# Two-layer graph attention: the row deviations of layer 1 on ScalarE in place of VectorE

**Trace summary.** The page is one execution under the profiler, slowest core; times in us unless marked ns, Lnnn a source line. Parts: engine busy times, 40 slices in busy tenths (PEclk is TensorE's granted clock), DMA queues, the critical chain, the costliest instruction groups (busy, mean ns, idle before and its releaser), DMA issues.

```text
span 210.7 us, 5970 instructions; the slowest of 8 cores (207.3 to 210.7 us)
## 1 busy us (share of the span) xinstructions
PE 192.1 (91%) x1944; PEld 163.0 (77%) x1944; DVE 179.8 (85%) x578; ACT 164.2 (78%) x512; POOL 172.4 (82%) x178
## 2 busy tenths in 40 slices
PE   7795998788999999899999999999999899699994
PEld 7695897677799876687888877897889588567953
DVE  1383999999979997999999999999998999746782
ACT  2575799999797985799779996799859793898550
POOL 1318979999999999999999999998998968874920
PEclk9999699999999999999999999999999999969999
DMA  5899930385659700598039601970079206970022
GB/s 138 229 287 166 186 135 0 88 187 135 185 114 207 193 1 3 150 248 219 0 97 256 152 2 32 247 223 5 0 188 239 79 0 175 242 235 5 0 75 75
DMA packets 14110, 27.38 MB, mean 130 GB/s; under 512 B 2304, under 2 KB 10496, under 8 KB 14080
## 3 DMA queue, kind: packets, MB, share of 16 engines
q1 hardware_dynamic: 14080, 27.01, 50.1%
HBM read 8.13 MB, written 1.57 MB: 46 GB/s over the span
## 4 chain that ended last, share of the span: by engine, by line
PE 40%; DVE 22%; SPq 13%; issue 10%; DMA 7%; ACT 6%; DVEq 0%; ACTq 0%
PE values_bank L1103 10%; SPq L409 9%; PE misc_bank L1186 8%; DVE neg L836 8%; PE misc_bank L1211 6%; DVE blocks L863 5%; DMA moved<-w0o 5%; PE misc_bank L1231 4%; ACT prob L662 4%; PE score_bank L1047 3%; DMA moved<-blocks 3%; PE misc_bank L1151 2%; PE misc_bank L1235 2%; DVE qk L807 2%; SPq L355 2%
## 5 line engine op out<-in xcount | busy, mean ns | idle before, releaser
L662 ACT ACTIVATE prob<-neg,guard 128x256 f32<-128x256 f32 x192 | 95.1, 500 | 1.0 <-DVE blocks L863 0.9
L836 DVE CUSTOM_DVE_ANT_0 neg<-score_bank,bias 128x256 f32<-128x256 f32 x192 | 70.1, 415 | 6.1 <-PE score_bank L1047 4.2
L491 POOL TENSOR_TENSOR half<-neg 128x512 f32<-128x512 f32 x48 | 61.5, 1293 | 2.9 <-DVE guard L836 1.1
L863 DVE STREAM_TRANSPOSE blocks<-prob 128x1024 f32<-128x1024 f32 x33 | 39.7, 1221 | 1.6 <-ACT prob L662 1.6
L662 ACT ACTIVATION_READ_ACCUMULATOR prob<-neg,guard 128x1 f32 x192 | 36.9, 192 | 0.0
L500 POOL TENSOR_TENSOR half<-half 128x512 f32<-128x512 f32 x24 | 31.1, 1296 | 0.9
L1047 PE MATMUL score_bank<-qk 32*128 32x256 f32 x576 | 24.7, 304 | 0.4 <-DVE guard L836 0.4
L1047 PEld LDWEIGHTS score_bank<-qk 32*128 32x128 f32 x576 | 19.8, 194 | 5.0 <-issue 4.0
L1103 PE MATMUL values_bank<-moved,values 128*32 128x256 f32 x264 | 19.7, 399 | 1.7 <-DMA moved<-blocks 1.7
L807 DVE TENSOR_TENSOR qk<-misc_bank,qk 128x512 fp32r<-128x512 f32 x24 | 16.5, 686 | 3.7 <-ACT qk L724 3.7
L504 POOL TENSOR_TENSOR guard<-half 128x256 f32<-128x256 f32 x24 | 17.6, 735 | 1.9
(11 more groups left out here) (129 smaller groups left out, 556.4 us busy)
## 6 DMA issues: line engine op xcount, KB each, us to landing
moved<-blocks SPq DMA_DIRECT2D x80, 160.0 KB, 3.2
moved<-blocks SPq DMA_DIRECT2D x32, 128.0 KB, 2.4
rows<-x SPq DMA_DIRECT2D x4, 384.0 KB, 8.9
out<-rows SPq DMA_DIRECT2D x8, 192.0 KB, 2.4
bias<-adj SPq DMA_DIRECT2D x4, 256.0 KB, 12.0
late_staging<-w0q SPq DMA_DIRECT2D x3, 192.0 KB, 8.2
blocks<-w0v SPq DMA_DIRECT2D x1, 576.0 KB, 7.3
moved<-w0o SPq DMA_DIRECT2D x1, 576.0 KB, 9.7
```

Source lines behind the costliest of these rows:

```text
L491: nc.gpsimd.tensor_tensor(half[:, step % GROUP:step % GROUP + PAIR, :, :], n[:, :, :, 0:N // 2], n[:, :, :, N // 2:N], ALU.add).then_inc(h ...
L662: nc.scalar.activation(prob[:, (u.k * HEADS + step) % PROB, q, :], neg[:, step % NEG, q, :], ACT.Exp, scale=-1.0, bias=guard[u.k % 2][:, g ...
L836: nc.vector.tensor_tensor_reduce(out=neg[:, step % NEG, q, :], in0=score_bank[step % GROUP][:, q * N:(q + 1) * N], in1=bias[u.t][:, q, :], ...
L863: nc.vector.transpose(blocks[:, :, place:place + PLACE].rearrange("p a (b i) -> p b a i", i=HEAD), prob[:, at:at + PAIR, :, :].rearrange(" ...
```

**Timings so far.**

- time, median of 3 runs (lowest to highest): 211.75 us (210.67 to 212.67)
- the profiled execution's own time: 212.55 us
- its span, on the slowest of 8 cores: 210.7 us (cores 207.3 to 210.7)
- TensorE busy: 192.1 us (91%)
- VectorE busy: 179.8 us (85%)
- GpSimd busy: 172.4 us (82%)
- ScalarE busy: 164.2 us (78%)
- the chain that ended last, by engine: PE 40%, DVE 22%, SP's DMA queue 13%, issue 10%, DMA 7%, ACT 6%

**Reference program.**

```python
def _layernorm(x, axis=-1, eps=1e-05):
    m = jnp.mean(x, axis=axis, keepdims=True)
    v = jnp.var(x, axis=axis, keepdims=True)
    return (x - m) / jnp.sqrt(v + eps)
...
    a = jnp.einsum('bnhd,bmhd->bhnm', q, k) * SCALE + encoding_bias[:, None, :, :]
    pad_mask = jnp.all(a == 0, axis=-1)
    a = jnp.where(pad_mask[..., None], -jnp.inf, a)
    a = jax.nn.softmax(a, axis=-1)
    a = jnp.nan_to_num(a)
    o = jnp.einsum('bhnm,bmhd->bnhd', a, v).reshape(B, N, HIDDEN)
    return o @ Wo.T + bo
h = jnp.maximum(_layernorm(x, axis=-1), 0.0)
x = x + _L0_gnn_ref(h, adj, adj, ...)
h = jnp.maximum(_layernorm(x, axis=-1), 0.0)
x = x + _L1_gnn_ref(h, adj, ...)
```

**Change tried.** For the units of layer 1 (`SUMMED`), ScalarE makes the sum of each row while copying it, turns it into the negated mean, and sums the squares of the differences from it; GpSimd takes its inputs from these. VectorE's two stages return at once for those units. All five order lists are new, and the preamble of the loads too.

```diff
+SUMMED = (4, 5, 6, 7)
...
+        def summed(u):
+            return u.k in SUMMED
+        def so_far(u, per_unit, done):
+            return per_unit * sum(summed(Unit(k, UNITS)) == summed(u) for k in range(u.k)) + done
...
             def invert_deviation(u, _=0):
-                pool.wait_ge(mean_done, u.count(TILES, TILES))
+                if summed(u):
+                    pool.wait_ge(squares_done, so_far(u, TILES, TILES))
+                else:
+                    pool.wait_ge(mean_done, so_far(u, TILES, TILES))
                 pool.wait_ge(normed_done, u.count(TILES, 0))
-                nc.gpsimd.tensor_scalar(var_eps[:, :], mean_var[:, :, 1], EPS, None, ALU.add).then_inc(eps_done, 1)
+                if summed(u):
+                    nc.gpsimd.tensor_scalar(var_eps[:, :], squares[:, :], 1.0 / H, EPS, ALU.mult, ALU.add).then_inc(eps_done, 1)
+                else:
+                    nc.gpsimd.tensor_scalar(var_eps[:, :], mean_var[:, :, 1], EPS, None, ALU.add).then_inc(eps_done, 1)
...
                 for i in range(TILES):
-                    scale = nc.gpsimd.tensor_scalar(shift[:, i:i + 1], mean_var[:, i, 0:1], inv_dev[:, i:i + 1], -1.0,
-                                                    ALU.mult, ALU.mult)
+                    if summed(u):
+                        scale = nc.gpsimd.tensor_scalar(shift[:, i:i + 1], minus_mean[:, i:i + 1], inv_dev[:, i:i + 1],
+                                                        None, ALU.mult)
+                    else:
+                        scale = nc.gpsimd.tensor_scalar(shift[:, i:i + 1], mean_var[:, i, 0:1], inv_dev[:, i:i + 1],
+                                                        -1.0, ALU.mult, ALU.mult)
...
+            def sum_rows(u, i):
+                if not summed(u):
+                    return
+                act.wait_ge(result_done, Unit.of(0, u.t, UNITS).count(TILES, i + 1))
+                act.wait_ge(rowsT_ready, u.count(TILES, 0))
+                act.wait_ge(shift_done, u.count(1, 0))
+                nc.scalar.activation(normed[:, i, :], rows_of(u)[:, i, :], ACT.Copy, accum_out=row_sums[:, i:i + 1]
+                                     ).then_inc(summed_done, 1)
+            def sum_squares(u, _):
+                if not summed(u):
+                    return
+                act.wait_ge(summed_done, so_far(u, TILES, TILES))
+                nc.scalar.activation(minus_mean[:, :], row_sums[:, :], ACT.Copy, scale=-1.0 / H).then_inc(minus_mean_done, 1)
+                act.wait_ge(minus_mean_done, so_far(u, 1, 1))
+                for i in range(TILES):
+                    nc.scalar.activation(normed[:, i, :], rows_of(u)[:, i, :], ACT.Square, bias=minus_mean[:, i:i + 1],
+                                         accum_out=squares[:, i:i + 1]).then_inc(squares_done, 1)
...
             def statistics(u, i):
+                if summed(u):
+                    return
...
             def mean(u, i):
+                if summed(u):
+                    return
```

The preamble of the loads, as it is after the change (before it, the bias of graph 0 came after the rows of graph 1, and the value weights after the second third):

```diff
+                (load_rows, 0, 0), (load_bias, 0, 0), (load_third, 0, 0), (load_third, 0, 1), (load_third, 0, 2),
+                (load_third, 0, 3), (load_weights, 0, 2), (load_third, 0, 4), (load_third, 0, 5), (load_rows, 1, 0),
+                (load_weights, 0, 3), (load_rows, 2, 0), (load_bias_row, 0, 0), (load_bias_row, 0, 1),
```

The new loop of ScalarE (the loops and tails of the other engines are likewise reordered):

```diff
             for k in range(-ahead, 8):
                 for stage, role, i in (
+                    (copy_probT, late, 9), (late_weights_high, late, 0), (normalise, attend, 1),
+                    (weights_high, attend, 2), (copy_probT, late, 10), (rows_high, attend, 0), (exps, output, 0),
+                    (rows_high, attend, 1), (exps, output, 1), (exps, output, 2), (copy_probT, late, 11),
+                    (exps, output, 3), (sum_rows, project, 0), (copy_qk, attend, 0), (exps, output, 4),
+                    (sum_rows, project, 1), (exps, output, 5), (copy_qk, attend, 1), (copy_share, late, 0),
+                    (exps, output, 6), (exps, output, 7), (sum_squares, project, 0), (exps, output, 8),
+                    (copy_share, late, 1), (heads_high, late, 0), (copy_qk, attend, 2), (weights_high, attend, 3),
+                    (exps, output, 9), (heads_high, late, 1), (copy_probT, output, 8), (exps, output, 10),
+                    (exps, output, 11), (normalise, project, 0),
                 ):
```

More of the change, by code:

```diff
@@ L116, in build @@
         mean_var = sb("mean_var", [P, TILES, 2])
+        row_sums = sb("row_sums", [P, TILES])
+        minus_mean = sb("minus_mean", [P, TILES])
+        squares = sb("squares", [P, TILES])
         var_eps = sb("var_eps", [P, TILES])
@@ L198, in build @@
         mean_done = sem("mean_done")
+        summed_done = sem("summed_done")
+        minus_mean_done = sem("minus_mean_done")
+        squares_done = sem("squares_done")
         rows_low_done = sem("rows_low_done")
@@ L435, in _ @@
             for stage, k, i in (
[L436 to L440, removed]
+                (load_rows, 0, 0), (load_bias, 0, 0), (load_third, 0, 0), (load_third, 0, 1), (load_third, 0, 2),
+                (load_third, 0, 3), (load_weights, 0, 2), (load_third, 0, 4), (load_third, 0, 5), (load_rows, 1, 0),
+                (load_weights, 0, 3), (load_rows, 2, 0), (load_bias_row, 0, 0), (load_bias_row, 0, 1),
+                (load_bias, 1, 0), (load_rows, 3, 0), (load_second_bias_rows, 0, 0), (load_bias, 2, 0),
+                (load_bias, 3, 0), (load_late_weights, 0, 0), (load_second_bias_rows, 1, 0),
             ):
@@ L445, in _ @@
                 for stage, role, i in (
-                    (move_blocks, project, 0), (move_blocks, project, 1), (store, late, 0),
-                    (load_late_weights, norm, 0), (store, late, 1),
-                    (load_second_bias_rows, norm, 0),
+                    (load_late_weights, project, 0), (store, late, 1), (move_blocks, project, 0),
+                    (load_second_bias_rows, norm, 0), (move_blocks, project, 1), (store, output, 0),
                 ):
@@ L574, in _ @@
                 for stage, role, i in (
[L575 to L580, removed]
+                    (late_weights_low, attend, 1), (add_rest, project, 1), (invert_deviation, ahead, 0),
+                    (heads_low, attend, 0), (heads_low, attend, 1), (add_half, project, 4), (add_half, project, 5),
+                    (add_rest, project, 2), (weights_low, norm, 3), (add_half, norm, 0), (add_half, norm, 1),
+                    (spread_head_share, project, 0), (add_rest, norm, 0), (add_output_bias, norm, 0),
+                    (add_half, norm, 2), (add_half, norm, 3), (weights_low, ahead, 2),
+                    (late_weights_low, project, 0),
                 ):
@@ L584, in _ @@
             for stage, k, i in (
-                (add_half, 7, 3), (add_rest, 7, 1), (heads_low, 6, 0), (heads_low, 6, 1), (add_half, 7, 4),
-                (add_half, 7, 5), (add_rest, 7, 2), (add_half, 7, 2), (add_output_bias, 7, 0),
+                (add_rest, 7, 1), (heads_low, 6, 0), (heads_low, 6, 1), (add_half, 7, 2), (add_half, 7, 4),
+                (add_output_bias, 7, 0), (add_half, 7, 5), (add_rest, 7, 2), (add_half, 7, 3),
             ):
@@ L740, in _ @@
             for stage, k, i in (
-                (third_high, 0, 0), (normalise, 0, 0), (normalise, 0, 1), (rows_high, 0, 0), (third_high, 0, 1),
-                (rows_high, 0, 1), (third_high, 0, 2), (third_high, 0, 3), (third_high, 0, 4), (third_high, 0, 5),
+                (third_high, 0, 0), (third_high, 0, 1), (normalise, 0, 0), (normalise, 0, 1), (third_high, 0, 2),
+                (rows_high, 0, 0), (sum_squares, 0, 0), (sum_rows, 0, 0), (rows_high, 0, 1), (third_high, 0, 3),
+                (sum_squares, 1, 0), (weights_high, 0, 2), (sum_rows, 0, 1), (third_high, 0, 4), (third_high, 0, 5),
             ):
@@ L759, in _ @@
             for stage, k, i in (
[L760 to L764, removed]
+                (exps, 7, 0), (copy_probT, 6, 10), (exps, 7, 1), (exps, 6, 11), (exps, 7, 2), (copy_probT, 6, 11),
+                (exps, 6, 10), (exps, 7, 3), (exps, 7, 4), (copy_last, 7, 0), (exps, 7, 5), (copy_last, 7, 2),
+                (exps, 7, 6), (exps, 7, 7), (exps, 7, 8), (copy_share, 6, 0), (heads_high, 6, 0), (copy_last, 7, 4),
+                (copy_share, 6, 1), (exps, 7, 9), (exps, 7, 10), (heads_high, 6, 1), (exps, 7, 11),
+                (copy_last, 7, 6), (copy_last, 7, 8), (copy_last, 7, 9), (copy_share, 7, 0), (copy_last, 7, 10),
                 (copy_last, 7, 11), (copy_share, 7, 1), (heads_high, 7, 0), (heads_high, 7, 1),
@@ L782, in mean @@
             def mean(u, i):
-                dve.wait_ge(stats_done, u.count(TILES, i + 1))
+                if summed(u):
+                    return
+                dve.wait_ge(stats_done, so_far(u, TILES, i + 1))
                 dve.wait_ge(shift_done, u.count(1, 0))
@@ L990, in _ @@
             for stage, k, i in (
```

(33 more changed lines are left out.)

**Estimate beforehand.** The prediction took VectorE as the bound, with TensorE at 21.5 us a unit limiting the relief. Counting 1.5 us gained over layer 1 and nothing for the start or reordered tail, it forecast 210.2 us, range 207.5 to 213.5.

**After the run.** New time over old: 1.0195, so slower.

The kernel became slower: 215.81 and 215.83 us with the change against 211.21 us before it (median of 4), a ratio of 1.0195 with a 95% interval of 1.0122 to 1.0268. Executions in which the cores of one die were over 1% longer at a lower granted clock, or that took over 1.5% more than the fastest of the same kernel, are left out of every median time and ratio here: two of four with the change (228.2 and 227.8 us), two of four of the kernel in which GpSimd waits (217.6, which is the one profiled, and 217.8 us), one of four of the kernel with less GpSimd work (227.3 us) and one of seven of the kernel before (216.1 us). A second measurement of the changed kernel, on another occasion, gave 215.8 us and a ratio of 1.0154 (1.0107 to 1.0201). The spans of the eight cores, from a core's first instruction to its last, have a median of 212.2 us (209.1 before).

What follows compares the result with a forecast made beforehand.

Steps and rivals of the forecast that it cites:

- slower as the least likely outcome: Whole kernel: slower by over 1% had chance 0.27, against 0.40 for faster by over 1% and 0.33 for within 1%.
- the start: Loads ahead of the output weights: the same set in another order, so no time was counted for it.
- the gain of 1.5 us in the middle: Four units of layer 1: taking half the statistics off VectorE was counted as 1.5 us less in the kernel's time.
- The loads ahead of the output weights are the same set in another order, so I count nothing for the start: First loads of the kernel: reordering them was claimed to change the time by nothing.
- VectorE sets the pace, with TensorE half a microsecond behind it: From 91 to 157 us: VectorE, busy 21.51 to 22.00 us of each 22, limits the units; TensorE has 21.34 to 21.69.
- at most about 0.5 can reach the end: Each layer 1 unit: of 1.4 us taken from VectorE about 0.5 at most shortens the kernel, as TensorE stays at 21.5.
- I count 1.5 us: Over the four units of layer 1: the gain entered in the forecast, out of at most 2 us.
- The costs of the passes: ScalarE, each layer 1 unit: four added passes over 384 columns cost 2.7 to 3.6 us, the negated mean about 0.2.
- The strongest way to the other side: Layer 1: ScalarE's waits between dependent steps do not shrink, so it paces units at about 22.9 us; kernel 215 us.

Runs made afterwards that it cites:

- the kernel in which GpSimd waits: The changed kernel with one added wait: GpSimd begins the low part of layer 0's value weights after VectorE's six low parts; ratio 1.0080 to the kernel before.
- the kernel with less GpSimd work: The changed kernel with GpSimd's output bias addition cut from 384 columns to 8; 215.8 us, ratio 1.0138 to the kernel before.

**Why the prediction was wrong.**

The prediction was 210.2 us in a range of 207.5 to 213.5, with slower as the least likely outcome. The kernel takes 215.8 us. Two terms of its sum were wrong: the start, which it put at nothing, cost 2.1 us, and the gain of 1.5 us in the middle did not come.

**The main cause.** The new order of the first loads and stages makes the first unit late, and this is carried to the end. With only these put back in the old order, and everything else of the change kept, the kernel took 213.6 us, a ratio of 1.0073 (1.0044 to 1.0102) to the kernel before instead of 1.0154 (1.0107 to 1.0201); the median core lost 1.2 us to the kernel before and not 3.3. Two things happen in that start. The bias of graph 0 is loaded ahead of the weights, and the last key and query weights land 1.1 us later (14.1 and not 13.0 us). ScalarE prepares the value weights earlier, so GpSimd's 2.7 us pass over them now runs while VectorE makes its fifth low part of the weights, which takes 2.3 to 3.1 us instead of 0.56 on every core. The statistics of unit 1 stand behind it in VectorE's order, and GpSimd waits 3.25 us for them (0.09 before). With one added wait that only keeps the two passes apart the ratio was 1.0080 (1.0050 to 1.0110), and the median core was 1.0 us faster than with the change; how the rest of the 2.1 us divides between later loads and later stages stays open. So does the cause of the remaining 1.2 us of the 3.3, which come from the rest of the change.

**"The loads ahead of the output weights are the same set in another order, so I count nothing for the start": this step failed most dearly.** The output weights did land at nearly the same time (16.6 and 17.3 us), but the first unit does not wait for them alone; it waits for the weight thirds inside the set, and a different order of loads and stages there let two passes collide. Nothing counted, 2.1 us measured.

**"VectorE sets the pace, with TensorE half a microsecond behind it": this step failed too.** VectorE was busy for 22.00, 21.51 and 22.00 us of three windows of 22 us, and relieving it brought nothing that could be measured. With the statistics put back on VectorE, and the new orders kept, the kernel took 216.7 us, a ratio of 1.0182 (1.0128 to 1.0236) against 1.0154 (1.0107 to 1.0201) with the sums on ScalarE; from the end of the first unit to that of the last it took 145.2 us, against 145.0. That holds for the new orders; with the old ones the sums on ScalarE gave 229.2 us through other waits, so what the relief is worth there stays open. The Trainium skill, "Perfetto Trace Analysis", section "Identifying the Most-Contended Engine", says to optimize first the engine with the highest occupancy; by busy time that was VectorE here, and this case does not bear the rule out. The prediction counted GpSimd among the full engines, with 21.1 to 21.3 us in the first two windows, but took its bound from TensorE alone. GpSimd's gaps from 62 to 130 us add up to no more than 2.4 us and are nearly all handovers of 0.14 us or less; while each unit brings it a 2.7 us pass over late weights, it needs 23.0 us a unit before the change and 23.1 to 23.4 us with it, and not the 22 us that the prediction took for a unit.

**Of the 1.4 us a unit taken from VectorE "at most about 0.5 can reach the end", and "I count 1.5 us": wrong for the same reason.** No more than 0.2 us of it is seen. GpSimd is part of why: with its bias additions cut from about 1.0 to 0.2 us each, 1.6 us a unit, units 4 and 5 came 0.7 us faster each. It is not the whole of it, as even then the place of the statistics made no measured difference: 144.0 us from the end of the first unit to that of the last with the sums on ScalarE, 143.7 with the statistics on VectorE (215.8 and 214.8 us in all, with intervals that overlap). TensorE, busy for 21.2 to 21.6 us of 22, is the likely next limit; that is argued and not shown.

**The costs of the passes: right.** Forecast 2.7 to 3.6 us a unit on ScalarE and 0.2 for the mean; measured 3.2 us with it. VectorE lost 8 passes of 549 ns and 8 of 160 ns, as counted; its busy time fell by 4.4 us and not by 5.7, and the long low part alone adds 1.7.

**The strongest way to the other side** was named as ScalarE pacing layer 1 at 22.9 us a unit, to 215 us. That the time came out near this is chance, as it did not come about in this way: under the new orders three units of layer 1 took 68.0 us with no sums on ScalarE at all, and 68.4 with them.

Putting the sums on ScalarE while keeping the old orders of everything else gave 229.2 us, so the move needed other orders; but the move itself paid nothing, and the new orders cost the 2%.

**What to carry to other kernels.**

Before taking work off the busiest engine, lay the instructions of every engine in the stretch end to end. One that has only handovers of 0.1 us between them, as GpSimd here, is full at 97%, and a second full engine can leave nothing of the first one's relief. Order within the first loads is not free because the set is the same: follow each first transfer to the pass that waits for it, and look at which passes of VectorE and GpSimd come to lie side by side. Where the engines run nearly full for many units, time lost ahead of that stretch can be paid at the end in full: here the kernels with the new and with the old start were 1.8 us apart at the end of the first unit and 2.0 at the end of the last.

**What was not expected of the hardware.**

A VectorE pass of 0.55 us over two SBUF inputs took as long as was left of GpSimd's 2.7 us pass over SBUF and 0.4 us more, up to 3.06 us, on all eight cores. GpSimd's pass was not lengthened by it on six cores (2.69 to 2.71 us, against 2.68 to 2.70 before), and took 3.01 and 3.08 us on two. On these two a low part of VectorE had begun 0.09 and 0.05 us ahead of GpSimd's pass.

Part of VectorE's 22 us in the kernel before was such waiting, and not work that could be taken off it. One small pass of VectorE over two SBUF inputs, its durations over the span (shortest, median and longest in ns):

```profile
L890 DVE SCALAR_TENSOR_TENSOR head_share<-largest,inverse x7: 171/416/894, 43.9 to 180.4; 128x24 f32<-128x24 f32 x7
```

In the three windows it took 621, 320 and 894 ns, each time ending 0.04 us behind an instruction of GpSimd; twice, with no instruction of GpSimd beside it, it took 171 and 174 ns.
